# Moving two additions of an attention's front from TensorE to GpSimd and VectorE, with the instruction lists in a new order

## What was changed

GpSimd gets a function that adds the numerator's two parts in the scratch tile of one of them; VectorE multiplies that tile, instead of `PA`, with the receptance. The output product alone is left in `PB`; VectorE adds `PB` to the residual tile `U`, in place of the copy by ScalarE. All four lists of the front are ordered anew. Cut from the lists below are their middle parts on ScalarE and VectorE.

```diff
@@ -323,23 +323,11 @@
                 pe.wait_ge(v_weighed, q + 1)
                 mixed_product(PA[q], 2, q, r_out)
 
-            def numerator(q):
-                pe.wait_ge(r_tanh, q + 1)
-                pe.wait_ge(num_own, q + 1)
-                pe.wait_ge(num_kept, q + 1)
-                add(PA[q], [(ident, tile(q, 1)), (ident, tile(q, 5))], num_made)
-
             def att_output(q):
                 pe.wait_ge(weights_set, 1)
                 pe.wait_ge(wkv_made, q + 1)
                 pe.wait_ge(a_summed, q + 1)
-                pe.wait_ge(plain_made, q + 1)
-                for n in range(NB):
-                    mm(blocks(PB[q])[:, n, :], ident, blocks(U[q])[:, n, :], start=True, stop=False,
-                       skip_group_check=True)
-                    last = mm(blocks(PB[q])[:, n, :], blocks(tile(q, 6))[:, n, :], att[:, 3, :], start=False, stop=True,
-                              skip_group_check=True)
-                last.then_inc(att_out, 1)
+                back(PB[q], [att[:, 3, :]], [tile(q, 6)]).then_inc(att_out, 1)
 
             def keys(q, j):
 
@@ -451,24 +439,23 @@
             pe.wait_ge(loaded_m, 16)
             pe.wait_ge(loaded_a, 16)
             for step, unit in (
-                    (turn1, 0), (turn1, 1), (key_product, 0), (value_product, 0), (key_product, 1), (added, 0),
-                    (value_product, 1), (added, 1), (turn1, 2), (turn1, 3), (receptance_product, 0),
-                    (value_product, 2), (key_product, 2), (numerator, 0), (value_product, 3), (key_product, 3),
-                    (receptance_product, 1), (att_output, 0), (added, 2), (numerator, 1), (added, 3), (turn2, 0),
-                    (att_output, 1), (receptance_product, 2), (first_keys, 0), (numerator, 2), (more_keys, 0),
-                    (turn2, 1), (receptance_product, 3), (channel_receptance, 0), (channel_values, 0),
-                    (first_keys, 1), (numerator, 3), (att_output, 2), (more_keys, 1), (turn3, 0), (att_output, 3),
-                    (gate0, 0), (channel_receptance, 1), (up0, 0), (turn2, 2), (gate1, 0), (channel_values, 1),
-                    (gate2, 0), (up1, 0), (first_keys, 2), (up2, 0), (turn2, 3), (more_keys, 2), (first_down, 0),
-                    (channel_values, 2), (first_keys, 3), (channel_receptance, 2), (turn4, 0), (turn3, 1),
-                    (more_keys, 3), (inputs, 0), (gate0, 1), (channel_receptance, 3), (up0, 1), (turn3, 2),
-                    (gates, 0), (gate0, 2), (gate1, 1), (up0, 2), (channel_values, 3), (x_projection, 0), (gate1, 2),
-                    (up1, 1), (dt_late_half, 0), (up1, 2), (dt_first_half, 0), (turn3, 3), (gate2, 1), (up2, 1),
-                    (gate2, 2), (up2, 2), (gate0, 3), (up0, 3), (first_down, 1), (gate1, 3), (first_down, 2),
-                    (gate2, 3), (up1, 3), (up2, 3), (turn4, 1), (first_down, 3), (turn4, 2), (inputs, 1), (inputs, 2),
-                    (gates, 1), (turn4, 3), (gates, 2), (inputs, 3), (x_projection, 1), (gates, 3), (dt_late_half, 1),
-                    (x_projection, 2), (dt_late_half, 2), (dt_first_half, 1), (x_projection, 3), (dt_first_half, 2),
-                    (dt_late_half, 3), (dt_first_half, 3)):
+                    (turn1, 0), (key_product, 0), (turn1, 1), (value_product, 0), (key_product, 1), (added, 0),
+                    (turn1, 2), (value_product, 1), (key_product, 2), (value_product, 2), (added, 1),
+                    (receptance_product, 0), (added, 2), (turn1, 3), (value_product, 3), (key_product, 3),
+                    (receptance_product, 1), (receptance_product, 2), (att_output, 0), (turn2, 0), (added, 3),
+                    (att_output, 1), (att_output, 2), (first_keys, 0), (more_keys, 0), (turn2, 1),
+                    (receptance_product, 3), (turn2, 2), (channel_values, 0), (first_keys, 1),
+                    (channel_receptance, 0), (first_keys, 2), (more_keys, 1), (att_output, 3), (more_keys, 2),
+                    (channel_receptance, 1), (channel_values, 1), (turn2, 3), (channel_values, 2), (first_keys, 3),
+                    (channel_receptance, 2), (turn3, 0), (more_keys, 3), (turn3, 1), (gate0, 0), (up0, 0), (gate0, 1),
+                    (channel_receptance, 3), (up0, 1), (turn3, 2), (gate1, 0), (channel_values, 3), (gate1, 1),
+                    (gate0, 2), (gate2, 0), (up0, 2), (gate1, 2), (up1, 0), (gate2, 1), (up1, 1), (turn3, 3),
+                    (up1, 2), (gate0, 3), (gate2, 2), (gate1, 3), (up0, 3), (gate2, 3), (up2, 0), (up1, 3), (up2, 1),
+                    (first_down, 0), (up2, 2), (first_down, 1), (up2, 3), (first_down, 2), (first_down, 3),
+                    (turn4, 0), (turn4, 1), (inputs, 0), (inputs, 1), (turn4, 2), (gates, 0), (turn4, 3), (gates, 1),
+                    (inputs, 2), (inputs, 3), (x_projection, 0), (gates, 2), (gates, 3), (dt_late_half, 0),
+                    (x_projection, 1), (x_projection, 2), (dt_late_half, 1), (dt_first_half, 0), (x_projection, 3),
+                    (dt_late_half, 2), (dt_first_half, 1), (dt_first_half, 2), (dt_late_half, 3), (dt_first_half, 3)):
                 step(unit)
 
             def gate(q, j):
@@ -656,10 +643,6 @@
                                       bias=shift[q][:, n:n + 1], scale=rstd[q][:, 0, n:n + 1])
                 last.then_inc(plain_made, 1)
 
-            def take_attention(q):
-                act.wait_ge(att_out, q + 1)
-                activation(U[q][:], PB[q], ACT.Copy).then_inc(x_att, 1)
-
             def second_h(q):
                 act.wait_ge(turned[2], q + 1)
                 activation(H[q][:, 1:T + 1], PA[q], ACT.Identity, bias=v(LN2B), scale=v(LN2G)).then_inc(h2_made, 1)
@@ -756,30 +739,28 @@
                 activation(DT[q][:], PS[q][:], ACT.Softplus).then_inc(dt_made, 1)
 
             for step, unit in (
-                    (minus_weights, 0), (key_weights, 0), (other_weights, 0), (value_weights, 0), (first_h, 0),
-                    (receptance_weights, 0), (first_norm, 0), (first_h, 1), (first_norm, 1), (copy_values, 0),
...
-                    (keep_gate, 0), (silu1, 1), (silu0, 2), (conv_silu, 0), (take_stack, 0), (take_low, 0),
-                    (silu1, 2), (take_bc, 0), (second_part, 0), (softplus, 0), (third_norm, 3), (silu2, 1),
-                    (silu2, 2), (silu0, 3), (silu1, 3), (silu2, 3), (fourth_norm, 1), (fourth_norm, 2),
-                    (begin_conv, 1), (begin_conv, 2), (keep_gate, 1), (fourth_norm, 3), (keep_gate, 2),
-                    (conv_silu, 1), (begin_conv, 3), (take_low, 1), (take_stack, 1), (conv_silu, 2), (keep_gate, 3),
-                    (take_bc, 1), (take_bc, 2), (take_low, 2), (conv_silu, 3), (second_part, 1), (take_stack, 2),
-                    (softplus, 1), (take_low, 3), (second_part, 2), (take_bc, 3), (take_stack, 3), (softplus, 2),
-                    (second_part, 3), (softplus, 3)):
+                    (minus_weights, 0), (key_weights, 0), (other_weights, 0), (first_h, 0), (value_weights, 0),
+                    (first_norm, 0), (receptance_weights, 0), (first_h, 1), (first_norm, 1), (exp_kept, 0),
+                    (first_norm, 2), (exp_added, 0), (first_h, 2), (exp_over, 0), (exp_under, 0), (copy_values, 0),
...
+                    (silu0, 3), (silu2, 2), (silu1, 3), (silu2, 3), (fourth_norm, 0), (fourth_norm, 1),
+                    (begin_conv, 0), (begin_conv, 1), (keep_gate, 0), (fourth_norm, 2), (fourth_norm, 3),
+                    (keep_gate, 1), (conv_silu, 0), (begin_conv, 2), (begin_conv, 3), (take_low, 0), (take_bc, 0),
+                    (keep_gate, 2), (conv_silu, 1), (keep_gate, 3), (conv_silu, 2), (take_bc, 1), (take_stack, 0),
+                    (take_low, 1), (conv_silu, 3), (take_bc, 2), (take_low, 2), (second_part, 0), (take_stack, 1),
+                    (softplus, 0), (take_stack, 2), (take_bc, 3), (take_stack, 3), (take_low, 3), (second_part, 1),
+                    (softplus, 1), (second_part, 2), (softplus, 2), (second_part, 3), (softplus, 3)):
             def normed5(q):
@@ -957,13 +938,19 @@
 
             def scale_numerator(q):
                 dve.wait_ge(num_made, q + 1)
-                ve.scalar_tensor_tensor(out=tile(q, 7), in0=tile(q, 7), scalar=1.0, in1=PA[q],
+                dve.wait_ge(r_tanh, q + 1)
+                ve.scalar_tensor_tensor(out=tile(q, 7), in0=tile(q, 7), scalar=1.0, in1=tile(q, 1),
                                         op0=ALU.add, op1=ALU.mult).then_inc(num_scaled, 1)
 
             def finish_wkv(q):
                 dve.wait_ge(den_inv, q + 1)
                 dve.wait_ge(num_scaled, q + 1)
                 ve.tensor_tensor(tile(q, 6), tile(q, 7), tile(q, 4), ALU.mult).then_inc(wkv_made, 1)
+
+            def take_attention(q):
+                dve.wait_ge(att_out, q + 1)
+                dve.wait_ge(plain_made, q + 1)
+                ve.tensor_tensor(US[q], PB[q], US[q], ALU.add).then_inc(x_att, 1)
 
             def second_stats(q):
                 dve.wait_ge(x_att, q + 1)
```

(93 more changed lines are left out.)

## What the kernel has to compute

```python
x = x + rwkv_block(layernorm(x))
# in the block, z is its input:
h = ln(z, g1, b1); hx = shift(h)
k, v, r = (mix(h, hx, tm) @ w.T for tm, w in ...)      # three products
# wkv, a scan over positions:
p  = maximum(pp, u + k); e1 = exp(pp - p); e2 = exp(u + k - p)
out = (e1 * aa + e2 * v) / (e1 * bb + e2)              # numerator / denominator
p2 = maximum(pp + w, k)
aa = exp(pp + w - p2) * aa + exp(k - p2) * v
bb = exp(pp + w - p2) * bb + exp(k - p2);  pp = p2
z = z + (sigmoid(r) * out) @ att_ow.T                  # the attention's residual
h = ln(z, g2, b2); hx = shift(h)
z = z + sigmoid(mix(h, hx, f_tmr) @ f_rw.T) * (square(relu(mix(h, hx, f_tmk) @ f_kw.T)) @ f_vw.T)
```

## Baseline

| | |
|---|---|
| time, median of 3 runs | 414.15 us (413.42 to 414.6) |
| profiled execution, its own time | 414.05 us |
| its span in the trace | 412.3 us |
| busy: TensorE / VectorE / GpSimd / ScalarE | 81% / 82% / 62% / 56% |

### Profiler output for the unedited kernel

The page is one execution under the profiler, slowest core; times in us unless marked ns, Lnnn a source line. Parts: engine busy times, 40 slices in busy tenths (PEclk is TensorE's granted clock), DMA queues, the critical chain, the costliest instruction groups (busy, mean ns, idle before and its releaser), DMA issues.

```text
span 412.3 us, 3844 instructions
## 1 busy us (share of the span) xinstructions
PE 334.5 (81%) x1144; PEld 169.3 (41%) x1144; DVE 336.3 (82%) x503; ACT 230.5 (56%) x353; POOL 255.6 (62%) x186
## 2 busy tenths in 40 slices
PE   0899699999999998396667877788689987799865
PEld 0345467776646532032222332233325333254533
DVE  6799976675766594699999999989999999997412
ACT  2899479547571688645444445467445585254221
POOL 4454743522013100389999979999989999799010
PEclk9999899999999997579999989999999999999969
DMA  8200000000000000533323332233312533221000
GB/s 269 85 1 0 2 0 1 2 2 0 0 8 1 0 0 21 153 102 103 110 68 127 120 110 68 85 110 114 109 62 97 143 107 106 74 76 51 2 25 25
DMA packets 17559, 26.17 MB, mean 63 GB/s; under 512 B 1786, under 2 KB 6403, under 8 KB 17539
## 3 DMA queue, kind: packets, MB, share of 16 engines
q1 hardware_dynamic: 16194, 24.79, 19.2%
q10 hardware_dynamic: 1344, 1.14, 0.9%
HBM read 24.61 MB, written 1.31 MB: 63 GB/s over the span
## 4 chain that ended last, share of the span: by engine, by line
PE 35%; DVE 27%; issue 13%; ACT 11%; POOL 10%; DMA 2%; ACTq 0%; DVEq 0%; POOLq 0%
DVE SCR L1105 14%; DVE SCR L1093 7%; PE PS L299 7%; PE PS L292 7%; ACT PS L808 4%; POOL SCR L1245 4%; POOL XI L1245 2%; PE PS L388 2%; DMA ffn_int<-in_ffn_dram 2%; PE PS L513 2%; POOL SCR L1260 2%; PE PS L479 2%; PE PS L383 2%; PE PS L346 1%; PE PS L484 1%
## 5 line engine op out<-in xcount | busy, mean ns | idle before, releaser
L1105 DVE TENSOR_TENSOR_SCAN SCR<-PS,SCR 128x1024 f32<-128x1024 f32 x64 | 144.9, 2279 | 1.2 <-POOL SCR L1260 1.2
L808 ACT ACTIVATE PS<-DT,nega 128x511 f32<-128x511 f32 x128 | 83.0, 681 | 92.8 <-DVE SCR L1105 92.4
L1245 POOL TENSOR_TENSOR SCR<-SCR,PP 128x1024 f32<-128x1024 f32 x44 | 103.6, 2365 | 10.9 <-DVE SCR L1105 10.9
L513 PE MATMUL PS<-SCR,eye 128*128 128x512 f32 x176 | 85.6, 610 | 7.9 <-POOL SCR L1245 7.7
L1093 DVE TENSOR_TENSOR SCR<-DU,PS 128x1024 f32<-128x1024 f32 x48 | 57.5, 1198 | 1.3 <-PE PS L500 1.3
L1260 POOL TENSOR_TENSOR SCR<-DU,XI 128x512 f32<-128x512 f32 x32 | 40.9, 1280 | 26.4 <-DMA XI<-bc_rows 26.4
L513 PEld LDWEIGHTS PS<-SCR,eye 128*128 128x128 f32 x176 | 33.3, 195 | 41.2 <-issue 26.1
L1245 POOL TENSOR_TENSOR XI<-SCR,PP 128x1024 f32<-128x1024 f32 x20 | 47.4, 2377 | 2.5 <-DVE SCR L1105 2.5
L1164 POOL TENSOR_SCALAR rstd<-moments 128x4 f32<-128x4 f32 x20 | 4.5, 224 | 68.0 <-DVE moments L881 67.2
L500 PE MATMUL PS<-H,sel 128*128 128x512 bf16 x48 | 19.4, 405 | 32.7 <-DVE SCR L1093 31.2
L513 PE MATMUL PS<-XI,eye 128*128 128x512 f32 x80 | 37.8, 595 | 1.2 <-POOL XI L1245 1.2
(11 more groups left out here) (148 smaller groups left out, 581.7 us busy)
## 6 DMA issues: line engine op xcount, KB each, us to landing
PP<-bc_rows SPq DMA_DIRECT2D x64, 256.0 KB, 3.1
XI<-bc_rows SPq DMA_DIRECT2D x16, 256.0 KB, 3.2
out_dram<-X SPq DMA_DIRECT2D x4, 256.0 KB, 3.0
ffn_int<-in_ffn_dram ACTq DMA_DIRECT2D x1, 576.0 KB, 8.1
X<-in_x_dram SPq DMA_DIRECT2D x2, 256.0 KB, 3.7
X<-in_x_dram ACTq DMA_DIRECT2D x2, 256.0 KB, 5.7
sel<-in_sel_dram SPq DMA_DIRECT2D x1, 512.0 KB
att<-in_att_dram SPq DMA_DIRECT2D x1, 256.0 KB, 6.3
```

The source lines that it names most:

```text
L513: last = mm(bank_y[:, h, :], ident, term_ring[n % TERMS][:, h, :], start=False, stop=(n % NS == NS - 1), skip_group_check=True)
L808: last = activation(decay_ring[n % 2][:, h, 1:T], DT[g][:, h, 1:T], ACT.Exp, scale=nega[:, NS * h + s:NS * h + s + 1])
L1105: ve.tensor_tensor_scan(flat(state_ring[r]), flat(decay_ring[r % 2]), flat(drive_ring[r]), 0.0, ALU.mult, ALU.add).then_inc(scanned, 1)
L1245: gp.tensor_tensor(term_ring[n % TERMS], state_ring[r], c_ring[r].unsqueeze(1).to_broadcast([P, DH, T]), ALU.mult).then_inc(weighed, 1)
```

## On the chip

Slower: a run takes 0.53% more time than it did.

| | before | after |
|---|---|---|
| median | 414.15 us (5 runs, 412.5 to 414.6) | 416.19 us (5 runs, 415.13 to 416.4) |
| ratio | | 1.0053, 95% interval 1.0029 to 1.0078 |
| span of the profiled execution | 412.3 us | 414.6 us |
| TensorE's mean granted clock there | 0.958 | 0.946 |

The account below looks back on a forecast made before the run. The prediction took TensorE to bound the kernel where the change acts: 11.0 - 1.4 - 4.3 = 5.3 us gained, from 414.15 to about 409 us; predicted 409.0 us, between 404.5 and 416.0 us.

Parts of the forecast that it names:

- 11.0 us leave the binding engine: Where the change acts, TensorE bounds; it loses identity matmuls of numerator (7.5 us) and residual (3.5 us counted), 11.0 us gained.
- GpSimd has room, its additions only add latency: In the front, GpSimd takes four additions of about 1.28 us each; it has room, so they add only latency.
- VectorE's four additions at 0.69 us: In the front, VectorE takes four additions from PSUM, 2.8 us in all; half, 1.4 us, counts as cost.
- The fuller end costs 4.3 us: Last stretch before the scans: batch 0's preparation joins three others, adding a third of ScalarE's 12.94 us, 4.3 us.
- The way named to the other side: Early attention: three batches on binding VectorE delay first outputs, TensorE idles all 11.0 us, end costs 4.3: about 418 us; slower 0.23.

## Review

### Why the prediction was wrong

**The main cause.** The step that failed is the first: that TensorE bounds the kernel where the change acts, so that 11.0 us leave the binding engine and come back as time. This term is worth about nothing. With the 11 us of matmuls taken out of the kernel before and nothing added to any engine, the time was 1.0012 of before (0.9981 to 1.0043). All of that work lies before 73 us, in the attention, and there another engine's chain is about as long as TensorE's. In the kernel before, the chain that ended last does run on TensorE from 45.68 to 70.88 us, but ScalarE, from 56.90 to 75.90 us, waited once, for 0.25 us. With the matmuls out, ScalarE went through the same steps without a wait, and the last batch's second norm, at the end of the attention, came only 0.65 us earlier; the scans did not start earlier at all (169.62 us in place of 168.78). The prediction read "TensorE is full" from the stretch of 90 to 105 us, where none of the removed instructions stands, and carried it over. TensorE was the fullest engine from 45 to 75 us too (29.32 of 30 us), but work taken from a full engine gains only the distance to the next chain: VectorE had 14.31 of 15 us from 30 to 45 us and ScalarE 14.57 of 15 from 60 to 75.

**Why slower, not the same.** With a hole in its place, TensorE's granted clock fell to 0.50, the lower of its two levels (1.2 GHz), between 74 and 76 us, just where its dense stretch begins; two 512-column matmuls took 1.92 and 1.46 us that took 1.02 each at the full clock. Filling an earlier gap of 8 us with eight matmuls that nobody reads brought the changed kernel from 1.0053 (1.0029 to 1.0078) to 0.9992 of before (0.997 to 1.0014), with the clock at 1.00 from 72 to 78 us and the scans 1.44 us earlier. That idle work removes the loss is shown by the times; that the clock carries it is read from the traces for those 1.44 us. Why the earlier work spares this later dip is open: the gap directly ahead of it is 1.87 us long in both. With ScalarE's instructions of batch 0 for the Mamba block cut, which all lie behind the dip, the profiled execution had the same gap and no dip, without any spare work. That kernel's ten times fall into two groups, 411.37 to 413.49 us and 415.5 to 416.24 us, so the dip may come in some executions and not in others; only one of them has a trace, so this is not shown.

The Trainium skill, "TensorE: Matmul & The Clock Gate", Part 1, says that TensorE's clock is throttled by default and that activity releases it. The traces agree in part: 0.50 behind the gap in the changed kernel and 1.00 with the added work, but also 1.00 behind the same gap in the kernel with ScalarE's instructions cut.

**GpSimd has room, its additions only add latency: wrong in part.** GpSimd had room, but VectorE paid. In the old lists with the new additions, a VectorE addition of two SBUF tiles lasted from 34.16 to 35.91 us beside GpSimd's addition of 33.62 to 35.37, 1.75 us in place of 1.17, and the next product 1.52 in place of 0.68. This kernel, with the additions but the old lists, was at 1.0082 of before. In the changed kernel the scaling of the numerator became such an instruction (its second source moved from PSUM to SBUF) and rose from 0.68 to 0.95 us on average, and GpSimd's addition took 1.57 us in place of the 1.28 it was priced at. In the new lists the moved numerator was not the cost: with it alone put back on TensorE the kernel stood at 1.0144 of before.

The Trainium skill, "GPSIMD Engine Reference", section Specifications, says that GpSimd shares its SBUF interfaces with VectorE, with contention for VectorE instructions that have two SBUF inputs. The trace agrees, by the 1.75 us above.

**VectorE's four additions at 0.69 us: right.** They took 0.691 us each; what they cost of the total was not measured by themselves.

**The fuller end costs 4.3 us: mis-sized, and half of the account.** With batch 0's preparation for the Mamba block moved to the end, the time from the last addition of the first feed-forward block to the scans grew by 6.54 us (31.53 to 38.07). But that preparation left the stretch ahead of it, where TensorE is full (7.88 us of matmuls), and although batch 0's gate and up products came into that stretch (27.95 to 32.50 us of TensorE's work on the feed-forward block), it became 5.13 us shorter (51.59 to 46.46). The net is 1.4 us; the prediction charged the end and did not credit the middle. It also charged the end to ScalarE alone. By the chain of waits VectorE's convolutions set it, from 138.39 to 155.31 us; with VectorE's convolution of batch 0 cut to nearly nothing the scans started 0.07 us earlier, with ScalarE's work of batch 0 cut the end was 0.8 us shorter. So more than one chain is about as long there, and what both cuts together would give was not tried.

**The way named to the other side happened, smaller.** The prediction gave 418 us if three batches side by side made the first outputs late and TensorE idled for all of the 11 us. The first outputs came late (the second norm of batch 0 at 50.17 us in place of 46.38, of batch 1 at 62.28 in place of 57.82) and TensorE idled; the time was 416.19, as the shorter middle gave back most of what the end cost.

### What to carry to other kernels

Before you price work that leaves an engine, find the windows where these very instructions stand, and ask which engine's chain releases them and how far behind it the next engine's chain stands. A full engine in a later stretch says nothing of them, and a full one in the same stretch does not say how much can be gained. The cheapest test is to leave the work out and add nothing: if the time stays, there is nothing to gain by moving it as the order stands. Where an emptied TensorE has a dense stretch ahead, look at its granted clock at the start of that stretch.

### What the runs showed of the hardware

Useless work made a kernel faster: 6.9 us of unread matmuls took it from 1.0053 to 0.9992 of the kernel before. Where a dip of TensorE's clock falls decides its price here. The one from about 45 to 56 us in the changed kernel was longer and as deep, and with it cut to under 4 us no second norm of batches 0 to 2 moved by more than 0.16 us; the one at 72 to 76 us, at the start of the stretch where TensorE is full, moved what followed by 1.44 us.

A VectorE instruction with two SBUF sources can last to the end of GpSimd's work beside it. One mix took 3.19 us in the changed kernel, from 65.05 to 68.24, over two GpSimd instructions that ended at 67.68, where the group's mean before was 0.74:

```profile
65.05 3.19 DVE L965 SCALAR_TENSOR_TENSOR SCR<-SCR,vec,H 128x512 f32<-128x512 f32 x1 [0.93 <-POOL SCR L1202]
...
65.44 1.25 POOL L1179 TENSOR_TENSOR SCR<-SCR 128x512 f32<-128x512 f32 x1
66.66 1.02 POOL L1202 TENSOR_TENSOR SCR<-H 128x512 f32<-128x512 f32 x1
```

With the new lists and both additions left on TensorE the same mix took 3.19 us too, so it is the order that put the two engines side by side there.
